# Edge loop of a graph network kernel: four slots of gathered rows, and TensorE's next layer moved to the end of its body

### What does this kernel compute?

```python
row, col = edge_index                          # src, dst
m = concatenate([x[row], x[col]], axis=1)      # 16384 x 256
m = relu(m @ Wm1 + bm1)
m = relu(m @ Wm2 + bm2)
m_sum = segment_sum(m, row, num_segments=1024)
...
# later layers: attention over the edges with a softmax by dst, a capped mean
# over at most 10 edges of a row, a weighted sum over the edges
```

### What does the change do?

`G` has four slots in place of two and lies in the space of `SKT`; two buffers of the later attention layers and the weights `Wn1`, which lay in `G`, get a space of their own, so that `Wn1` is loaded without a wait. GpSimd asks for the pair four after the one whose message was formed, in rounds of four pairs. The copies into `SKT` wait until the gathers are over. In TensorE's body the transposes and the second layer stand at the end, for the next pairs, with those of the first pair ahead of the loop; at a block's end bank 5 is cleared first and the ranks of the next block are started before the wait for the copies.

```diff
-NASK = NPAIR + 4
+NASK = NPAIR + 6
+SLOTS = 4
...
-        stg = sb("stg", [P, 2, 4], u32)
-        G = sb("G", [P, 2, 2, 2, F2])
+        stg = sb("stg", [P, SLOTS, 4], u32)
+        EC01 = sb("EC01", [P, 2, N])
+        SKT = sb("SKT", [P, NB, N], bf16)
+        G = SKT[:].rearrange("p b n -> p (b n)").bitcast(fp32).rearrange("p (s t k f) -> p s t k f", s=SLOTS, t=2, k=2)
...
-            eng.wait_ge(S("gathers_over"), 1)
-            eng.wait_ge(S("kept_out"), NB)
             eng.dma_start(Wn1, I["L0_gnn_Wn1"].rearrange("(k p) n -> p k n", p=P)).then_inc(S("wn_loaded"), 16)
...
-            def gather(i, s):
-
-                eng.wait_ge(S("stg_ready"), 2 * i + s + 1)
-                eng.wait_ge(S("msg_ready"), 2 * i - 1 + s)
-                g.sem_inc(S("pairs_asked"), 1)
+            def ask(s, landed):
+
                 rows(s, 0, 0)
                 rows(s, 0, 1)
                 rows(s, 1, 0)
-                eng.wait_ge(S(f"slot{1 - s}_landed"), 64 * i + 64 * s)
+                eng.wait_ge(S(f"slot{(s - 1) % SLOTS}_landed"), landed)
                 g.sem_inc(S("gathered"), 1)
                 rows(s, 1, 1)
...
+            for s in range(1, SLOTS):
+                ask(s, 64)
+            with eng.Fori(1, rounds) as i:
+                for s in range(SLOTS):
+                    eng.wait_ge(S("stg_ready"), SLOTS * i + s + 1)
+                    eng.wait_ge(S("msg_ready"), SLOTS * i + s - SLOTS + 1)
+                    g.sem_inc(S("pairs_asked"), 1)
+                    ask(s, 64 * i + (64 if s else 0))
+            eng.wait_ge(S("slot3_landed"), 64 * rounds)
             g.sem_inc(S("gathered"), 1)
-            with eng.Fori(1, rounds) as i:
-                gather(i, 0)
-                gather(i, 1)
...
+            eng.wait_ge(S("gathers_over"), 1)
             for b in range(NB):
                 eng.wait_ge(S("SKT_done"), b + 1)
...
-            link(v.tensor_scalar(off[:, 0:1], pb[:, NB - 1:NB], 3.0, None, ALU.add))
+            link(v.tensor_scalar(off[:, 0:1], pb[:, NB - 1:NB], SLOTS + 1.0, None, ALU.add))
             link(v.tensor_copy(npi[:, 0:1], off[:, 0:1]))
-            link(v.tensor_scalar(tabs[:, 2 * NB:2 * NB + 1], npi[:, 0:1], 1, None, ALU.arith_shift_right))
+            link(v.tensor_scalar(tabs[:, 2 * NB:2 * NB + 1], npi[:, 0:1], 2, None, ALU.arith_shift_right))
...
-                slot = g & 1
+                slot = g & (SLOTS - 1)
                 eng.wait_ge(S("gathered"), g + 2)
-                indices(g + 2, slot)
+                indices(g + SLOTS, slot)
...
             transposes()
             eng.wait_ge(S("spans"), 1)
+            eng.wait_ge(S("src_onehots"), 1)
+            ranks(((0, beforeb, 0), (1, onesb, 0), (1, beforeb, 1))).then_inc(S("ranks_restarted"), 1)
+            eng.wait_ge(S("m1_ready"), 1)
+            eng.wait_ge(S("msg_ready"), 2)
+            transposes()
+            second_layer(0)
+            second_layer(1).then_inc(S("m2_done"), 1)
             with eng.Fori(0, NB) as b:
...
-                eng.wait_ge(S("src_onehots"), g0 + 1)
-                ranks(((0, beforeb, 0), (1, onesb, 0), (1, beforeb, 1))).then_inc(S("ranks_restarted"), 1)
                 with eng.Fori(g0, end) as g:
-                    eng.wait_ge(S("m1_ready"), g + 1)
-                    eng.wait_ge(S("msg_ready"), g + 2)
-                    transposes()
-                    second_layer(0)
-                    second_layer(1).then_inc(S("m2_done"), 1)
-
                     eng.wait_ge(S("ranks_read"), g + 1)
...
                     last.then_inc(S("pair_done"), 1)
 
+                    eng.wait_ge(S("m1_ready"), g + 2)
+                    eng.wait_ge(S("msg_ready"), g + 3)
+                    transposes()
+                    second_layer(0)
+                    second_layer(1).then_inc(S("m2_done"), 1)
+
+                t.matmul(bank(5), zeros[:, 0:P], zeros[:, 0:BANK], start=True, stop=True)
+                eng.wait_ge(S("src_onehots"), end + 1)
+                ranks(((0, beforeb, 0), (1, onesb, 0), (1, beforeb, 1))).then_inc(S("ranks_restarted"), 1)
                 eng.wait_ge(S("counts_out"), b + 1)
                 eng.wait_ge(S("msum_out"), b + 1)
-                for k in range(6):
+                for k in range(5):
                     t.matmul(bank(k), zeros[:, 0:P], zeros[:, 0:BANK], start=True, stop=True)
```

More of the change, by code:

```diff
@@ L177, in gnn_kernel @@
         Qtab = nc.dram_tensor("Qtab", [N, F2], fp32, kind="Internal").ap()
-        Wn1 = G[:].rearrange("p s t k f -> p (s t k f)").rearrange("p (k n) -> p k n", k=4)
+        Wn1 = EC01[:].rearrange("p i n -> p (i n)").rearrange("p (k n) -> p k n", k=4)
         Wn2 = late[:, 1, :].rearrange("p (k n) -> p k n", k=4)
@@ L210, in gnn_kernel @@
         mask = n1T[:].rearrange("p m n -> p (m n)").bitcast(bf16).rearrange("p (b n) -> p b n", b=NB)
-        SKT = sb("SKT", [P, NB, N], bf16)
         RINGS = 3
@@ L215, in gnn_kernel @@
         Eb = [cntf[:], hnT[:], Wm[:].rearrange("p w k f -> p (w k f)")]
-        EC = [G[:, i, :, :, :].rearrange("p t k f -> p (t k f)") for i in range(2)]\
+        EC = [EC01[:, i, :] for i in range(2)]\
             + [edge[:].rearrange("p i f -> p (i f)")]
@@ L299, in _ @@
             eng.wait_ge(S("tabs"), 1)
-            rounds = eng.value_load(tabs[0:1, 2 * NB:2 * NB + 1], min_val=2, max_val=NPAIR // 2 + 1)
+            rounds = eng.value_load(tabs[0:1, 2 * NB:2 * NB + 1], min_val=3, max_val=NPAIR // SLOTS + 1)
             eng.wait_ge(S("tables_stored"), 32)
@@ L318, in gather @@
                 rows(s, 1, 0)
-                eng.wait_ge(S(f"slot{1 - s}_landed"), 64 * i + 64 * s)
+                eng.wait_ge(S(f"slot{(s - 1) % SLOTS}_landed"), landed)
                 g.sem_inc(S("gathered"), 1)
                 rows(s, 1, 1)
-            eng.wait_ge(S("stg_ready"), 2)
+            eng.wait_ge(S("stg_ready"), SLOTS)
             for t in range(2):
@@ L327, in _ @@
             g.sem_inc(S("gathered"), 1)
[L328 to L331, removed]
-            g.sem_inc(S("gathered"), 1)
-            with eng.Fori(1, rounds) as i:
-                gather(i, 0)
-                gather(i, 1)
-            eng.wait_ge(S("slot1_landed"), 64 * rounds)
-            g.sem_inc(S("gathered"), 1)
-            eng.wait_ge(S("slot0_landed"), 64 * rounds)
+            for s in range(1, SLOTS):
[7 more added lines that the diff above has]
+            eng.wait_ge(S("slot3_landed"), 64 * rounds)
+            g.sem_inc(S("gathered"), 1)
+            for s in range(SLOTS):
+                eng.wait_ge(S(f"slot{s}_landed"), 64 * rounds)
             g.sem_inc(S("gathers_over"), 1)
@@ L673, in _ @@
             eng.wait_ge(S("indices_ready"), 2)
-            for slot in range(2):
+            for slot in range(SLOTS):
                 indices(slot, slot)
@@ L724, in _ @@
             eng.wait_ge(S("gathered"), 2)
-            indices(2, 0)
+            indices(SLOTS, 0)
             v.tensor_tensor(MS[:], G[:, 0, 0, :, :], G[:, 0, 1, :, :], ALU.add).then_inc(S("msg_ready"), 1)
             def message(g):
-                slot = g & 1
+                slot = g & (SLOTS - 1)
                 eng.wait_ge(S("gathered"), g + 2)
-                indices(g + 2, slot)
+                indices(g + SLOTS, slot)
                 eng.wait_ge(S("t_done"), g)
@@ L740, in _ @@
             eng.wait_ge(S("gathered"), 3)
-            indices(3, 1)
+            indices(SLOTS + 1, 1)
             eng.wait_ge(S("t_done"), 1)
```

### Where does the old version spend its time?

One profiled execution on the slowest core, in us unless ns is written; L12 is line 12 of the kernel. 1 busy time (PEld: TensorE's weight loads), 2 busy tenths in 40 slices (PEclk: granted clock), 3 DMA queues, 4 the chain that ended last, 5 costly groups with the idle time before them and its releaser, 6 DMA issues.

```text
span 967.8 us, 17393 instructions
## 1 busy us (share of the span) xinstructions
PE 800.4 (83%) x4959; PEld 526.8 (54%) x4969; DVE 681.5 (70%) x1922; ACT 512.7 (53%) x972; POOL 478.9 (49%) x372
## 2 busy tenths in 40 slices
PE   2999859898989898889887966998779976997547
PEld 2778448686868787778774453332422233322533
DVE  7999965666566666566668059995799759996451
ACT  2410036565656565556565215996298946996000
POOL 0000077676767676757670003895079813994000
PEclk9999979999999999999999988999789989999759
DMA  3300033232323232323341000000000000000000
GB/s 76 108 5 0 4 101 100 90 102 88 103 81 100 90 103 88 102 75 98 92 98 49 1 1 0 1 1 0 1 0 1 0 1 0 1 1 1 1 1 22
DMA packets 23696, 43.19 MB, mean 45 GB/s; under 512 B 7025, under 2 KB 14194, under 8 KB 23666
## 3 DMA queue, kind: packets, MB, share of 16 engines
q0 software_dynamic: 13440, 36.72, 12.9%
q1 hardware_dynamic: 10226, 6.11, 2.2%
HBM read 40.18 MB, written 2.62 MB: 44 GB/s over the span
## 4 chain that ended last, share of the span: by engine, by line
PE 39%; DVE 18%; POOL 18%; issue 17%; ACT 4%; DMA 2%; DVEq 2%; POOLq 1%; ACTq 0%
POOL G L306 10%; PE PS L1217 10%; PE PS L974 7%; POOL G L349 5%; PE PS L1114 3%; PE PS L1152 3%; POOL edge L349 2%; DMA G<-Qtab,stg 2%; DVE edge L735 2%; DVE scratch L821 2%; PE PS L1263 2%; DVE hots L821 2%; PE PS L1082 1%; PE PS L1246 1%; PE PS L1178 1%
## 5 line engine op out<-in xcount | busy, mean ns | idle before, releaser
L306 POOL DMA_INDIRECT G<-Ptab,stg x140 | 135.7, 969 | 145.2 <-DVE stg L571 78.3
L306 POOL DMA_INDIRECT G<-Qtab,stg x140 | 143.1, 1022 | 42.7 <-issue 29.6
L349 POOL TENSOR_TENSOR G<-cntf,CT 128x1024 f32<-128x1024 f32 x30 | 71.8, 2394 | 165.0 <-ACT cntf L501 161.1
L402 ACT ACTIVATE hots<-hots,sew 128x128 bf16<-128x128 bf16 x408 | 126.6, 389 | 49.9 <-PE PS L1031 43.9
L1217 PE MATMUL PS<-G,HX 128*33 128x512 f32 x264 | 127.0, 615 | 24.1 <-POOL G L349 20.1
L414 ACT ACTIVATE late<-PS 128x512 f32<-128x512 f32 x68 | 40.6, 597 | 87.5 <-PE PS L1026 87.5
L1217 PEld LDWEIGHTS PS<-G,HX 128*33 128x33 f32 x264 | 26.6, 113 | 109.5 <-issue 57.0
L773 DVE TENSOR_SCALAR OHd<-early,dstf 128x1024 bf16<-128x1024 f16 x136 | 60.4, 486 | 33.4 <-PE PS L1031 32.9
L1025 PE MATMUL PS<-Wm,edge 128*128 128x256 f32 x272 | 82.3, 385 | 0.0
L1026 PE MATMUL PS<-Wm,edge 128*128 128x256 f32 x272 | 81.4, 381 | 0.0
L1082 PE MATMUL PS<-scratch,late 128*128 128x128 f32 x544 | 76.3, 284 | 0.0
(11 more groups left out here) (310 smaller groups left out, 1766.1 us busy)
## 6 DMA issues: line engine op xcount, KB each, us to landing
G<-Ptab,stg POOLq DMA_INDIRECT x140
G<-Qtab,stg POOLq DMA_INDIRECT x140
Ptab<-BT SPq DMA_DIRECT2D x1, 1024.0 KB, 4.7
Qtab<-BT SPq DMA_DIRECT2D x1, 1024.0 KB, 7.7
G<-in_L_gnn_Wn SPq DMA_DIRECT2D x1, 1024.0 KB, 5.5
x<-in_x SPq DMA_DIRECT2D x1, 512.0 KB, 4.2
Wm<-in_L_gnn_Wm SPq DMA_DIRECT2D x2, 256.0 KB
out_x<-x SPq DMA_DIRECT2D x1, 512.0 KB, 3.2
```

The source lines that it names most:

```text
L306: g.indirect_dma_start(out=G[:, s, t, k, :], out_offset=None, in_=(Ptab, Qtab)[t], in_offset=bass.IndirectOffsetOnAxis(ap=stg[:, s, 2 * t ...
L349: g.tensor_tensor(EC[n % RINGS], Eb[pooled(n) % RINGS], CT[:, n % NB, :], ALU.mult)\
L402: a.activation(OHe[:, k, j, :], OHs[:, k, :], ACT.Copy, scale=sew[:, j, bass.ds(2 * g + k, 1)])
```

### How long did it take before?

| what | value |
|---|---|
| time, median of 3 runs | 969.14 us (968.3 to 970.53) |
| time of the profiled execution | 969.66 us |
| its span | 967.8 us |
| TensorE busy | 800.4 us, 83% |
| VectorE busy | 681.5 us, 70% |
| ScalarE busy | 512.7 us, 53% |
| GpSimd busy | 478.9 us, 49% |
| TensorE busy from 125 to 525 us | 347.75 of 400 us |
| VectorE, ScalarE, GpSimd busy there | 254.82, 239.89, 273.84 us |

### What did the forecast say?

It took GpSimd's gather pace and TensorE's work as two close limits on the edge loop. Against 25 us of stands removed it set 10 us of added issue and about 8 us for the last body; it took 21 us off: 948 us, range 940 to 958.

### What happened to the run time?

Run time went down by 1.0%.

The kernel with the change took 959.85 us, median of 6 runs (959.13 to 960.58), beside 970.44 us (968.3 to 971.29) of the kernel before: the ratio is 0.9895, with a 95% interval of [0.9882, 0.9907]. It is faster by 1.1%, about 10.6 us.

What follows compares the result with a forecast made beforehand.

Steps and rivals of the forecast that it cites:

- fills the wait of 1.79 us before the clearing matmuls: At TensorE's block ends, the next layer of about 2.5 us fills this wait, about 8 x 1.8 = 14 us.
- TensorE's own limit: In the edge loop, TensorE is busy 347.75 of 400 us; about 14 us less brings its limit to about GpSimd's.
- GpSimd's stands: In the edge loop, GpSimd stood about 25 us, mostly for lack of a free slot; with four slots these go.
- The two added pairs: Rounding to four slots makes 72 pairs asked in place of 70, 2 x 5.13 = 10 us more of GpSimd issue.
- The end of the loop: Last message at 483 us, about 8 us more for TensorE's last body; SK transposes start near 491 to 494 us.
- The wait of the copies into `SKT`: Copies after the SK transposes wait for all gathers, 118.84 + 72 x 5.18 = 492 us, and some 2.5 us to land.
- The way to the other side: GpSimd's pace limits throughout, added pairs cost 10 us, stands remain: about 975 us; chance of slower by over 0.2%: 0.04.

Runs made afterwards that it cites:

- first trace after the change: The profiled execution of the whole change, against the kernel before: 955.64 us.
- second trace: The whole change once more with no edit, measured once on another chip: 962.74 us; the kernel before took 973.11 us there.

### Why was the prediction wrong?

The prediction said 948 us with a range of 940 to 958 us; measured were 959.85 us. The direction was right, and the gain was 10.6 us where 21 us were forecast.

**Main cause.** Four slots free the loop from the gathers, and alone they bring the kernel to 952.4 us from 969.7 us. The new order of TensorE's work gives 7.4 us of that back. It gathers TensorE's waits at each block end into one of 2.4 us, behind which the granted clock falls to 1.2 GHz for 3.4 us, once for 6.8 us. With eleven more matmuls put into that wait the same kernel took 951.2 us, at full clock throughout the loop. That lies within the forecast range, so the clock is what the forecast lacked.

**The step that failed.** The prediction held that at the block ends the next layer "fills the wait of 1.79 us before the clearing matmuls", and took 8 x 1.8 = 14 us off TensorE's own limit. That wait did vanish. But the next thing that TensorE needs is the reading of the ranks by VectorE. It comes only behind VectorE's three passes over the block just ended and 2.18 us in which VectorE turns its loop over blocks and loads the bounds of the next one. TensorE reached that point earlier and stood there: 16.7 us in seven waits, where the two waits before it had come to 12.7 + 3.4 us. The new order with the two old slots won nothing (971.7 us beside 969.7 us, interval of the ratio [0.9998, 1.0027]).

**The term that was missing.** The prediction priced all TensorE work at full clock. In the trace before, the clock lacked 3.4 us in sum over the loop; after, 11.9 us in one trace and 17.1 us in another. TensorE was then the limit and could make up only part of it: with the clock held up by the added matmuls the transposes of SK behind the loop started 7.1 us earlier (495.37 us in place of 502.47 us). The Trainium skill, "TensorE: Matmul & The Clock Gate", section "Part 1: The HAM clock gate", says that the throttled state is the default and that activity releases it. The traces agree in this much: the clock fell behind TensorE's waits and rose again while TensorE worked, with the eight matmuls of the aggregation at 2.02 us behind the wait and 1.11 us at full clock.

**GpSimd's stands.** That 25 us of stands would go, above all at block ends, was right: in the first trace after the change GpSimd went from gather to gather with 0.30 us between, and only two stands of 0.6 us. In the second trace, with its longer stretches at 1.2 GHz, it stood again for up to 3.1 us. The two added pairs were priced rightly, but every pair took a little longer than set: 5.24 us in place of 5.13 to 5.18 us, so that the gathers ended at 495.84 us and not at 492 us.

**The end of the loop.** It was forecast that the transposes of SK would start between 491 and 494 us. With the slots alone they started at 493.04 us, as forecast; with the whole change they started at 502.47 us, and with the whole change at full clock at 495.37 us. The wait of the copies into `SKT` for the end of all gathers was forecast to end near 494.5 us. With the slots alone it ended at 498.16 us and was the last thing in the way, so the new rule that `SKT` shares its space with the slots has a price too, which the low clock hid in the whole change.

**The way to the other side.** The prediction feared that GpSimd's pace was the limit throughout and that the kernel would take 975 us. It was not: GpSimd's share of the chain fell from 18% to 10%. But it is the next limit close by. In a run that took two of VectorE's three passes out of the block ends the clock stayed up, and TensorE then waited 15.3 us for one-hots held up by late messages, where it had waited 3.0 us.

### What carries over to other kernels?

When work is moved into a wait, look for the next thing that the engine needs: here the wait moved from ScalarE's copy at the block end to VectorE's reading of the ranks and joined with the one behind it. Look also at what the awaited engine does in that time: most of this wait is VectorE turning its loop and loading two loop bounds. Whether loading them earlier would take the wait away was not tested. Two waits with matmuls between them were cheaper than one of about the same sum, because of what TensorE's clock does behind it; if a wait of a few microseconds cannot be taken away, harmless matmuls in it can pay. And of a change in two parts, time each alone: here one part gave 17 us and the other took 7 us of them.

### What did the runs show of the hardware?

TensorE had been busy nearly without a break (25.00 of 25 us in the stretch from 375 to 400 us after the change) and still fell to 1.2 GHz behind a single wait of 2.4 us, followed by another of 0.9 us, at six, seven and seven of seven block ends in three traces with the new order. Behind waits of 1.57 us and 0.59 us with 1.46 us of clearing matmuls between them, and one of 0.8 us some 3 us later, it did so at none of seven (the slots alone). In the kernel before it fell at two places, behind a wait of 2.06 us and behind two of 1.98 and 1.95 us with 1.3 us of matmuls between them; the other waits for late one-hots, none longer than 1.53 us, left it up, and so did single ones of 1.80 and 1.94 us in the run with VectorE's passes moved. The same kernel had 11.9 us lacking in one execution and 17.1 us in another on a second chip, where the attention layers began 4 us later.
